# Scatters of token rows moved behind the last edge gather; index loads reordered

**Profile.** One profiled execution on the slowest core, in us unless ns is written; L12 is line 12 of the kernel. 1 busy time (PEld: TensorE's weight loads), 2 busy tenths in 40 slices (PEclk: granted clock), 3 DMA queues, 4 the chain that ended last, 5 costly groups with the idle time before them and its releaser, 6 DMA issues.

```text
span 6052.8 us, 110721 instructions
## 1 busy us (share of the span) xinstructions
PE 4329.8 (72%) x28637; PEld 3093.4 (51%) x28701; DVE 3566.7 (59%) x10076; ACT 2464.5 (41%) x4956; POOL 2963.7 (49%) x2950
## 2 busy tenths in 40 slices
PE   2777687774256777777777777777777777759994
PEld 1555455553134555555555555555555555537773
DVE  8888888875245565566566556556656556631223
ACT  1545555552023344344434334434434433434441
POOL 0000000000777777777767766776776676225552
PEclk8888888877566777677667767767767767879997
DMA  3110000004222223232223222222222222124447
GB/s 105 35 35 28 34 28 34 28 34 80 30 41 35 35 42 41 39 48 41 38 37 46 39 36 45 40 36 44 39 37 40 41 39 35 34 58 141 139 139 220
DMA packets 511025, 320.38 MB, mean 53 GB/s; under 512 B 210094, under 2 KB 445662, under 8 KB 510222
## 3 DMA queue, kind: packets, MB, share of 16 engines
q0 software_dynamic: 93568, 67.73, 11.6%
q1 hardware_dynamic: 316542, 188.72, 11.3%
q10 hardware_dynamic: 100624, 60.96, 3.8%
HBM read 189.64 MB, written 101.00 MB: 48 GB/s over the span
## 4 chain that ended last, share of the span: by engine, by line
PE 39%; DVE 30%; issue 12%; ACT 9%; POOL 4%; DVEq 4%; DMA 2%; SPq 1%; ACTq 0%; POOLq 0%
PE pS L1102 4%; PE p L1304 4%; DVE spare L1345 4%; PE p L1114 3%; POOL spare L626 3%; PE pS L946 3%; ACT big L800 2%; PE psG L1297 2%; PE pS L1297 2%; PE p L958 2%; PE p L1074 2%; DVE X L1750 2%; PE psG L1046 2%; DVE nb_ L1376 1%; DVE nb_ L1375 1%
## 5 line engine op out<-in xcount | busy, mean ns | idle before, releaser
L626 POOL DMA_INDIRECT spare<-node_rows,gidx x2322 | 2333.5, 1005 | 773.2 <-issue 694.3
L1345 DVE TENSOR_TENSOR spare<-spare 128x2048 f32<-128x2048 f32 (+1 forms) x442 | 748.9, 1744 | 34.1 <-ACT spare L665 27.2
L601 POOL PARTITION_ALL_REDUCE gmall<-gmx x1 | 2.3, 2313 | 1413.0 <-DVE gmx L1522 1413.0
L1074 PE MATMUL p<-dm,words 128*128 (+1 forms) x6912 | 242.3, 168 | 561.2 <-ACT words L657 561.2
L657 ACT ACTIVATE words<-psG 128x1024 bf16<-128x1024 bf16 x256 | 262.1, 1024 | 633.8 <-PE psG L1046 626.5
L1074 PEld LDWEIGHTS p<-dm,words 128*128 128x128 bf16 x6912 | 214.8, 101 | 590.5 <-issue 342.5
L1603 DVE SCALAR_TENSOR_TENSOR Og<-ring_dst,pair_base,iota 128x1152 bf16 (+1 forms) x258 | 366.3, 1420 | 203.1 <-SPq L507 165.6
L1659 DVE TENSOR_TENSOR pairw<-ring,p 128x72 f32<-128x72 f32 x256 | 59.7, 233 | 659.5 <-PE p L1074 340.1
L1114 PEld LDWEIGHTS p<-vext,spare 128*128 128x128 f32 x2048 | 398.6, 296 | 52.6 <-issue 45.5
L641 POOL DMA_INDIRECT yrows<-big,small x288 | 283.4, 984 | 280.2 <-DVE sm L1849 207.8
L1114 PE MATMUL p<-vext,spare 128*128 128x17 f32 x2048 | 401.3, 345 | 9.0 <-DVE bufC L1691 5.4
(11 more groups left out here) (412 smaller groups left out, 9467.0 us busy)
## 6 DMA issues: line engine op xcount, KB each, us to landing
spare<-in_m_W SPq DMA_DIRECT2D x148, 256.0 KB, 2.9
spare<-node_rows,gidx POOLq DMA_INDIRECT x2322
expert_rows<-yb SPq DMA_DIRECT2D x32, 1024.0 KB, 4.3
yb<-expert_rows ACTq DMA_DIRECT2D x32, 1024.0 KB
ring<-spare SPq DMA_DIRECT2D x258, 126.0 KB
ring<-xslot SPq DMA_DIRECT2D x74, 264.0 KB, 3.2
spare<-yrows SPq DMA_DIRECT2D x32, 512.0 KB, 8.8
ones_zero<-xrows SPq DMA_DIRECT2D x130, 67.0 KB
```

What stands on the lines that cost most here:

```text
L626: pool.indirect_dma_start(out=stage[:, h, 0, k, :], out_offset=None, in_=node_rows, in_offset=bass.IndirectOffsetOnAxis(ap=gidx[:, h, 0, k ...
L1074: m = pe.matmul(d8[:, k * 8:(k + 1) * 8], OT[:, k, :], dm3[:, bass.ds(block, 1), part, :].rearrange("p o f -> p (o f)"), start=(part == 0) ...
L1345: m = vec.tensor_tensor(y[o], x[0], x[1], op)
```

**Old kernel.**

| what | value |
|---|---|
| median of 3 runs | 6052.65 us |
| profiled execution, its own time / its span | 6054.6 / 6052.8 us |
| TensorE busy, weight load busy | 4329.8 us (72%), 3093.4 us (51%) |
| VectorE busy | 3566.7 us (59%) |
| ScalarE busy | 2464.5 us (41%) |
| GpSimd busy | 2963.7 us (49%) |
| mean granted TensorE clock | 0.755 of full |
| first gather, last gather start | 1511.0, 5125.0 us |

**Task.**

```python
x = x + dense_graph_attention(norm(x), adj)
x = x + edge_routed_ffn(norm(x), edge_index)
x = x + graph_transformer(norm(x), adj)
x = x + moe(norm(x))

# edge_routed_ffn: an attention over an edge list scores 4 experts for every node
e     = leaky_relu(a_src[src] + a_dst[dst])            # one row per edge, 4 heads
alpha = softmax of e over the edges of each dst
agg   = segment_sum(h[src] * alpha, dst)               # rows gathered by src, summed by dst
w     = softmax(top2(mean_heads(norm(agg))))
y     = sum over the 2 chosen experts of w * ffn_e(norm(x))

# moe: a shared expert for all tokens, and 2 of 8 private experts for each
y     = shared(norm(x)) + sum over top 2 of w_e * expert_e(norm(x))
```

**Modification.** GpSimd's two scatters in every turn of the edge loop, and the seven chunks behind it, become one loop over all 32 chunks behind the last gather; SyncE loads a chunk's rows and slots for it into one of two buffers, from the loop's end on. The distance of 28 blocks is gone: four dummy blocks are left, which pad the lists, and they are stored after the first index loads instead of before them. The gathers wait for a new semaphore, `stage_freed`. The source indices of the next turn are loaded as soon as a half is gathered, ahead of its copy into the ring, and the destinations go from DRAM into the ring instead of through `gidx`. The table `pair_blk` is no longer made.

```diff
-LAG = 28
+DUMMIES = Q
@@ SyncE
-            def load_idx(it, h):
-                col = sp.value_load(pair_col[0:1, bass.ds(it, 1)], ...)
-                sp.dma_start(gidx[:, h, 0, :], sorted_src[:, bass.ds(col + h * GT, GT)]).then_inc(gidx_in[h], 16)
-                sp.dma_start(gidx[:, h, 1, :].bitcast(F32), sorted_dst[:, bass.ds(col + h * GT, GT)]).then_inc(gidx_in[h], 16)
-            def load_rows(it):
-                blk = sp.value_load(pair_blk[0:1, bass.ds(it, 1)], ...)
-                wait(xrow_out, 16 * (blk // Q) + 16)
-                wait(meta_out, 16 * (blk // Q) + 16)
-                sp.dma_start(xstage[:, :].unsqueeze(1), xrows.rearrange("b p w -> p b w")[:, bass.ds(blk, 1), :]).then_inc(xstage_in, 16)
-            sp.wait_ge(xstage_clear, 2)
-            for b in range(LAG):
-                sp.dma_start(xrows[b], xstage[:, :]).then_inc(dummies_out, 16)
-            for h in range(2):
-                load_idx(0, h)
-            wait(dummies_out, 16 * LAG)
-            ...
-            load_rows(0)
+            def column(it, h):
+                return sp.value_load(pair_col[0:1, bass.ds(it, 1)], ...) + h * GT
+            def load_sources(it, h):
+                sp.dma_start(gidx[:, h, :], sorted_src[:, bass.ds(column(it, h), GT)]).then_inc(gidx_in[h], 16)
+            for h in range(2):
+                load_sources(0, h)
+            sp.sem_inc(stage_freed, 2)
+            ...
+            sp.wait_ge(dummy_made, 2)
+            for b in range(DUMMIES):
+                sp.dma_start(xrows[b], dummy).then_inc(dummies_out, 16)
             with sp.Fori(0, turns) as it:
                 for h in range(2):
                     slot = (it % (RING // 2)) * 2 + h
                     wait(gathered[h], 16 * GT * (it + 1))
+                    load_sources(it + 1, h)
                     wait(ring_freed, it * 2 + h + 1)
                     sp.dma_start(ring[:, bass.ds(slot, 1), :, :], stage[:, h, :, :, :]).then_inc(ring_out, 16)
-                    sp.dma_start(ring_dst[:, bass.ds(slot, 1), :], gidx[:, h, 1:2, :].bitcast(F32)).then_inc(ring_out, 16)
+                    sp.dma_start(ring_dst[:, bass.ds(slot, 1), :], sorted_dst[:, bass.ds(column(it, h), GT)].unsqueeze(1)).then_inc(ring_out, 16)
                     wait(ring_out, 64 * it + 32 * (h + 1))
                     sp.sem_inc(ring_filled, 1)
-                    load_idx(it + 1, h)
-                wait(scattered, 32 * it + 32)
-                load_rows(it + 1)
+                    sp.sem_inc(stage_freed, 1)
...
-            for k in range(LAG // Q):
-                ...
-                sp.dma_start(tails[k % 2], ...).then_inc(tail_in[k % 2], 16)
+            for c in range(NCH):
+                sp.wait_ge(xrow_out, 16 * (c + 2))
+                sp.wait_ge(meta_out, 16 * (c + 2))
+                if c > 1:
+                    sp.wait_ge(scattered[c % 2], 32 * Q * (c // 2))
+                sp.dma_start(listed[c % 2], xrows...[:, DUMMIES + c * Q:DUMMIES + (c + 1) * Q, :]).then_inc(listed_in[c % 2], 16)
             sp.wait_ge(tiles_ready, 1)
+            wait(dummies_out, 16 * DUMMIES)
@@ GpSimd
             with pool.Fori(0, turns) as it:
                 for h in range(2):
-                    if h == 1:
-                        pool.wait_ge(xstage_in, 16 * (it + 1))
-                        to_slots(xstage)
-                    pool.wait_ge(gidx_in[h], 32 * (it + 1))
+                    pool.wait_ge(gidx_in[h], 16 * (it + 1))
+                    pool.wait_ge(stage_freed, it * 2 + h + 1)
                     for k in range(GT):
                         pool.indirect_dma_start(out=stage[:, h, 0, k, :], in_=node_rows, ...).then_inc(gathered[h], 16)
-            for k in range(LAG // Q):
-                pool.wait_ge(tail_in[k % 2], 16 * (k // 2 + 1))
+            for c in range(NCH):
+                pool.wait_ge(listed_in[c % 2], 16 * (c // 2 + 1))
                 for q in range(Q):
-                    to_slots(tails[k % 2][:, q, :], tail_scattered[k % 2])
+                    row = listed[c % 2][:, q, :]
+                    for o in range(2):
+                        pool.indirect_dma_start(out=xslot, ..., in_=row[:, 0:ROW], ...).then_inc(scattered[c % 2], 16)
```

More of the change, by code:

```diff
@@ L96, in program @@
     NTAB = 80
-    assert NT + 2 <= NTAB and LAG % Q == 0
+    assert NT + 2 <= NTAB
     net = network(COLS, P)
@@ L113, in program @@
     expert_rows = nc.dram_tensor("expert_rows", (M, E0, P), F32, kind="Internal").ap()
-    xrows = nc.dram_tensor("xrows", (NB + LAG, P, ROW + 2), F32, kind="Internal").ap()
+    xrows = nc.dram_tensor("xrows", (NB + DUMMIES, P, ROW + 2), F32, kind="Internal").ap()
     xslot = nc.dram_tensor("xslot", (E1 * REG, ROW), F32, kind="Internal").ap()
@@ L179, in program @@
         ones, zero = ones_zero[:, 0:P], ones_zero[:, P:2 * P]
-        xstage = ones_zero[:, 0:ROW + 2]
+        dummy = ones_zero[:, 0:ROW + 2]
         zeros8 = ones_zero[:, 2 * P - E1:2 * P]
@@ L200, in program @@
         tabs = sb("tabs", [P, NP], I32)
-        pair_col, pair_blk, tile_expert = tabs[0:1, :], tabs[32:33, :], tabs[64:65, 0:NTAB]
+        pair_col, tile_expert = tabs[0:1, :], tabs[64:65, 0:NTAB]
         tile_base, region_end = tabs[96:97, 0:NTAB], tabs[96:97, NTAB:NTAB + E1]
@@ L221, in program @@
         stage = spare[0][:, 3688:3688 + 2 * GT * PW].rearrange("p (h o k w) -> p h o k w", h=2, o=1, k=GT)
-        gidx = sb("gidx", [P, 2, 2, GT], U32)
+        gidx = sb("gidx", [P, 2, GT], U32)
         ring_dst = sb("ring_dst", [P, RING, GT])
@@ L229, in program @@
         V3h = V3.bitcast(BF16).rearrange("p o s k (f t) -> p o s k f t", t=2)[:, :, :, :, :, 1]
-        tails = [spare[0][:, 2104 + t * Q * (ROW + 2):2104 + (t + 1) * Q * (ROW + 2)].rearrange("p (q w) -> p q w", q=Q) for t in range(2)]
+        listed = [spare[0][:, 2104 + t * Q * (ROW + 2):2104 + (t + 1) * Q * (ROW + 2)].rearrange("p (q w) -> p q w", q=Q) for t in range(2)]
         xr = spare[0][:, 3176:3176 + T]
@@ L348, in program @@
         d_split = sem("d_split")
-        xstage_clear = sem("xstage_clear")
+        dummy_made = sem("dummy_made")
         gidx_in = [sem("gidx_in0"), sem("gidx_in1")]
@@ L354, in program @@
         ring_freed = sem("ring_freed")
+        stage_freed = sem("stage_freed")
         y_in = sem("y_in")
@@ L360, in program @@
         meta_out = sem("meta_out")
[L361 to L364, removed]
+        listed_in = [sem("listed_in0"), sem("listed_in1")]
+        scattered = [sem("scattered0"), sem("scattered1")]
         tiles_ready = sem("tiles_ready")
@@ L476, in _ @@
             wait(sorted_out, 64)
-            def load_idx(it, h):
-                col = sp.value_load(pair_col[0:1, bass.ds(it, 1)], min_val=0, max_val=COLS + PAD - PT)
-                sp.dma_start(gidx[:, h, 0, :], sorted_src[:, bass.ds(col + h * GT, GT)]).then_inc(gidx_in[h], 16)
-                sp.dma_start(gidx[:, h, 1, :].bitcast(F32), sorted_dst[:, bass.ds(col + h * GT, GT)]).then_inc(gidx_in[h], 16)
-            def load_rows(it):
-                blk = sp.value_load(pair_blk[0:1, bass.ds(it, 1)], min_val=0, max_val=NB - 1)
-                wait(xrow_out, 16 * (blk // Q) + 16)
-                wait(meta_out, 16 * (blk // Q) + 16)
-                sp.dma_start(xstage[:, :].unsqueeze(1), xrows.rearrange("b p w -> p b w")[:, bass.ds(blk, 1), :]).then_inc(xstage_in, 16)
-            sp.wait_ge(xstage_clear, 2)
-            for b in range(LAG):
-                sp.dma_start(xrows[b], xstage[:, :]).then_inc(dummies_out, 16)
+            def column(it, h):
+                return sp.value_load(pair_col[0:1, bass.ds(it, 1)], min_val=0, max_val=COLS + PAD - PT) + h * GT
+            def load_sources(it, h):
+                sp.dma_start(gidx[:, h, :], sorted_src[:, bass.ds(column(it, h), GT)]).then_inc(gidx_in[h], 16)
             for h in range(2):
-                load_idx(0, h)
-            wait(dummies_out, 16 * LAG)
+                load_sources(0, h)
+            sp.sem_inc(stage_freed, 2)
             for stored in (xrow_out, meta_out):
-                sp.sem_inc(stored, 16 * (LAG // Q))
-            load_rows(0)
+                sp.sem_inc(stored, 16)
+            sp.wait_ge(dummy_made, 2)
+            for b in range(DUMMIES):
+                sp.dma_start(xrows[b], dummy).then_inc(dummies_out, 16)
             turns = sp.value_load(gstart[0:1, NB + 1:NB + 2], min_val=1, max_val=NP - 1)
@@ L506, in _ @@
                     wait(ring_out, 64 * it + 32 * (h + 1))
                     sp.sem_inc(ring_filled, 1)
-                    load_idx(it + 1, h)
-                wait(scattered, 32 * it + 32)
-                load_rows(it + 1)
+                    sp.sem_inc(stage_freed, 1)
             for h in range(2):
-                wait(gidx_in[h], 32 * turns + 32)
-            wait(xstage_in, 16 * turns + 16)
-            for k in range(LAG // Q):
[L516 to L521, removed]
+                wait(gidx_in[h], 16 * turns + 16)
@@ L523, in _ @@
```

(45 more changed lines are left out.)

**Outcome.** Change in run time: +0.51%.

The change makes the kernel slower: 6082.63 us (median of five runs, 6081.88 to 6083.41) against 6051.43 us for the kernel before (five runs beside it, 6050.11 to 6054.22). The ratio is 1.0051, 95% interval 1.0036 to 1.0066; the difference of the medians is 31.2 us. The profiled execution of after took 6082.06 us and its span is 6080.3 us; the span of before is 6052.8 us.

What follows compares the result with a forecast made beforehand. GpSimd's 256 scatters behind the loop were taken to set the expert tiles' start: loop 44 us earlier (30 + 14), scatters 338 us, then about 8 us, so tiles 24 us later; predicted 6077 us, range 6052 to 6100.

Steps and rivals of the forecast that it cites:

- About 14 us: Before the edge loop: loading indices first and storing four dummies instead of 28 gives about 14 us.
- The early turns: First fourteen or so edge-loop turns, where GpSimd leads: dropping two scatters (2.8 us) a turn pays up to 39 us.
- the discount: Early edge loop: 30 us taken of up to 39, as consumers get nearer their own pace when later stages join.
- the rest of the loop: Edge loop from 2000 to 5100 us: TensorE, ScalarE and VectorE carry the waits, so dropping scatters pays nothing.
- The queue: Behind the edge loop: all 256 scatters, from near 5101 us, take 338 us, end near 5439 us, after compute near 5350.
- The cost of one scatter: Scatters behind the edge loop: 0.98 + 0.30 us each, a few longer, taken as 1.32 us each.
- About 8 us: Between the scatters and the expert tiles: landing, tile load and issue take about 8 us.
- The tiles start 24 us later than before: Expert tiles start near 5447 us, against first tile load's issue at 5419.06 us plus 3.4 us: 24 us later.
- between last ring copy and first scatter: At the edge loop's end: the last ring store's landing and the first list load take about 7 us.

Runs made afterwards that it cites:

- two further kernels with the setup of before: Kernel before without the scatters of the first 28 turns, 6010.26 us; the same with first index loads ahead of four dummy stores, 6003.53 us.
- the two made from it: Changed kernel with scatters put back into the loop from turn 28 on, 5997.89 us; the same from turn 112 on, 6036.32 us.
- the fifth: Changed kernel with its scatters put back into the loop, two a turn from turn 28 on: 5997.89 us, ratio 0.9922 to the kernel before.

**Why the prediction was right.**

The forecast was slower, 6077 us in a range of 6052 to 6100; the kernel took 6082.63 us. The main cause of the outcome is the queue of 256 scatters behind the last gather. It takes 339.3 us in series on GpSimd and ends 88 us after the last chunk's compute (5443.23 against 5355.65 us), so TensorE idles for 94.79 us before the expert tiles, where it idled for 29.66 us. With all but 56 scatters put back into the loop, and the rest of the change kept, the kernel took 5997.89 us, against 6047.19 us for the kernel before beside it; with 224 behind the loop instead of 256 the tiles started 43.5 us sooner, for 32 scatters at 1.325 us.

Point by point:

- *About 14 us are gained because the first index loads no longer stand behind 28 stores of dummy rows.* Right: GpSimd's first gather waited 18.18 us before and 4.48 us after, 13.7 us less.
- *The early turns, which GpSimd leads, lose two scatters each: up to 39 us, taken as 30.* The mechanism was right and the discount too large. First gather to last ring copy fell by 37.0 us, and by 40.2 us when only the scatters of the first 28 turns were left out of the kernel before. Nearly all of the 37.0 us came in the first three iterations of four blocks, which took 292.6 us instead of 328.7 us; the fourth took 106.6 and 106.8 us, so from there on TensorE, VectorE and ScalarE set the pace in both kernels.
- *Nothing is gained in the rest of the loop, where GpSimd does not lead.* Right: 116.04 us an iteration with the scatters in it, 116.06 us without.
- *The queue starts at 5101 us, lasts 338 us and ends at 5439 us.* Measured 5103.90 us, 339.3 us and 5443.23 us. The cost of one scatter, 1.32 us, came from single rows of the scatters that stood behind the loop before (0.98 us and 0.30 us of issue, a few longer); it was 1.325 us. It depends little on bytes: a gather moves 128 rows of 112 bytes and a scatter 128 rows of 528, and their median busy times are 0.947 and 0.985 us.
- *About 8 us pass from the last scatter's end to the first work on the tiles.* Right: 7.2 us.
- *The tiles start 24 us later than before.* Measured 28.0 us. Two deviations cancelled, which is luck: in the profiled execution of after the setup stage, from which the change takes no more than the making of one table (0.35 us on VectorE), ended 6.9 us later than in that of before, and the loop gained 7 us more than was taken. With the setup of before the tiles would have started about 21 us later by this estimate, not 28. What is left is about 3 us more between last ring copy and first scatter (9.8 us, not 7), 1 us more in the queue and 1 us less behind it. The later setup is not of the change as far as the traces tell: two further kernels with the setup of before ended it as late as after did (last section).

Part of the start of the queue is not GpSimd's. Its last gather ended at 5073.36 us, and it stood idle for 30.54 us, because the first list load stands in SyncE's queue behind the last ring copies (the last at 5094.13 us), which by the code wait for free ring slots. Whether loading the lists from another queue would start the scatters up to 30 us sooner was not tried.

What an instruction's time on GpSimd means here is said by the Trainium skill, Perfetto Trace Analysis, section "DMA Instruction — SWDGE (GPSIMD)": such an instruction ends in the profile when its descriptors are written, not when the data have moved. The traces agree: a scatter is busy for 0.985 us and lands 2.3 us (median) after its issue.

**What to carry to other kernels.**

Work on an engine that does not set the pace can be free where it stands, as the two scatters a turn were in the steady part of the loop; gathered into one queue behind the last thing that the engine must do, it may set the end. Before moving it, multiply count by cost of one and compare the product with what runs beside it: here 256 x 1.325 us = 339 us against about 250 us of compute that was left. When such work costs something in one phase only, take it out of that phase alone: the scatters of the first 28 turns moved nothing, and the two kernels without them, with the loads first and all other scatters where they were, are 0.7% and 0.8% faster than the kernel before.

**What the runs showed of the hardware that was not expected.**

- A scatter whose rows are all out of bounds of the lists takes GpSimd as long as one that writes. Leaving out the 56 of them that stood in the first 28 turns was worth 37 us (6047.19 to 6010.26 us). In the kernel before, the 56 scatters of dummy rows and the 200 behind them in the loop (ns least, median, most):

```profile
L612 POOL DMA_INDIRECT xslot<-ones_zero x56: 998/1017/1492, 1522.6 to 2249.9; - x56
...
L612 POOL DMA_INDIRECT xslot<-ones_zero x200: 1002/1017/2199, 2275.4 to 5087.4; - x100
```

- The same setup code ended at different times. In the profiled executions of the kernel before and of the two that were made from it, it ended at 1492.43, 1499.24 and 1499.46 us; in those of the kernel after and of the two made from it, at 1499.31, 1486.42 and 1499.99 us. So up to 13.6 us of a difference between single spans can come from there; the cause is not known. The distance from first gather to last ring copy repeats better: four of the five kernels with light early turns took 3586.0 to 3590.0 us, and the fifth 3579.8 us.
- 95 us of idle TensorE cost nothing beyond themselves. Over most of the idleness (5356 to 5440 us) the granted clock was 0.52, near the lower of its two levels (1.2 GHz); in the first 178 us of the tile stage it was 0.98, near the higher (2.4 GHz), after 94.79 us of idleness as after 29.66 us, with 176.79 and 176.77 us busy.
